# Attention, expert and ternary feed-forward kernel: fp32 scores in row groups, ternary weights by rounding, DMA transposes, new orders and zero matmuls

### What does this kernel compute?

```python
x = x + xattn0(layernorm(x), ctx)     # 16 heads of 16; scores = q.k + rel. position bias, softmax, .v, wo
x = x + moe(layernorm(x))             # router 256x8, top 1 of 8 experts (256x256), times its probability
x = x + xattn1(layernorm(x), ctx, ctx)  # with biases on q, k, v, o; scores / 4; no position bias
x = x + ffn(layernorm(x))
def ffn(x):
    h = bitlinear(x, w_fc) + gate * (x @ v.T @ fast_b.T @ u.T)   # w_fc 1024x256
    r = maximum(h, 0)
    return bitlinear(r * r, w_proj)                              # w_proj 256x1024
def bitlinear(x, w):
    scale = clip(mean(abs(w), axis=1, keepdims=True), 1e-5)
    return x @ (clip(round(w / scale), -1, 1) * scale).T
```

### What does the change do?

- Scores: queries and keys stay fp32 in SBUF; each pair of heads takes 32 rows, so that four pairs stand in four row groups with a PSUM bank each; maxima are subtracted by a later matmul. The scale groups of both attention layers and all stores and loads of queries and keys go. For the maxima there are bf16 queries and keys.
- Bias lines are stored with heads side by side, in fp32 for the scores and bf16 for the maxima, and read back in long rows.
- Ternary weights: ScalarE multiplies by the inverse scale and adds 1.5 x 2^23; VectorE clips the low 16 bits to -1 and 1. DMA transposes on the SyncE queue turn them and the side matrix.
- Every PSUM tile has a home bank in a table (HOMES), and all five order lists are new.
- FILL names pieces ahead of which TensorE runs matmuls of zeros (128x512 bf16), 25 in all.

```diff
-RING = ["r0", "r1", "r2", "r3"]
-BANKS = ["tp", "at", "pj", "nd"] + RING
-TILE_BANKS = ["pj", "nd"]
+NBANKS = 8
...
+HOMES = {}
+for _text in """
+    ea0 7 4 | eb0 0 6 | ea1 3 1 | eb1 1 5 | m0 0417 4063 | c0 5 3 | c1 5 5 | c2 7 0 | c3 7 1 | pa 6 7 | pb 2 2 | bl 7
+    x0 3 6 | q0 2 0 | t0 5 3 | s0 2376 0416 | w0 7 0 | d0 3 0 | v0 3 3 | x1 1 6 | h 5 3 | x2 7 6 | q1 2 6 | t1 7 1
+    s1 1540 7341 | w1 5 0 | d1 4 1 | v1 6 3 | x3 4 3 | l 6 2 | ka0 7 | va0 2 | sa 4 | g0 5 | f0 2 | ka1 2 | r0 7 0
+    o0 26 56 | g 6 3 | g1 4 | b 5 4 | ea2 4 0 | eb2 0 7 | ea3 6 2 | eb3 5 5 | f1 3 | m1 7132 3276 | va1 0 | r1 0 6
+    o1 03 47 | sr 0
+""".replace("\n", "|").split("|"):
...
+FILL = {
+    ("ka0", 0): 2, ("bl", 0): 5, ("m0", 0): 2, ("m0", 1): 3, ("sa", 0): 3, ("g0", 0): 1, ("f1", 0): 4,
+    ("w1", 0): 1, ("x3", 0): 3, ("o1", 1): 1,
 }
...
+def turn(name, c, k=0):
+
+    bank, order = HOMES[name, c][k], ORDERS["pe"]
+    earlier = sum(HOMES.get(piece, []).count(bank) for piece in order[:order.index((name, c))])
+    return earlier + HOMES[name, c][:k].count(bank)
...
+        kbh = 2 * [sb("kbh", [P, KT, S, 2 * PJ], BF16)]
+        kbs = [sb(f"kbs{l}", [P, KT, 2, S]) for l in range(2)]
         vb = [sb(f"vb{l}", [P, NP, 2 * DH]) for l in range(2)]
...
-            def queries_out(l):
-
-                def piece(c):
-                    sp.wait_ge(freed["pj"], use("pj", f"q{l}", c, 1))
-                    sp.dma_start(qd[l, c].rearrange("a (m p) t -> p (a m) t", p=P), qhl[:, :, cols(c)]).then_inc(q_stored[l][c], 16)
-                return piece
-
-            def queries_in(l):
-
-                def piece(c):
-                    sp.wait_ge(q_stored[l][c], 16)
-                    for n, part in enumerate((0, 0, 1)):
-                        sp.dma_start(qs[l][n * 2 * DH:(n + 1) * 2 * DH, :, cols(c)],
-                                     qd[l, c, part].rearrange("(a p) t -> p a t", a=NP)).then_inc(qs_ready[l][c], 16)
-                return piece
...
             def bias_keys(c):
 
-                sp.wait_ge(lines_stored, 16)
+                sp.wait_ge(lines_stored, 48)
                 sp.wait_ge(zeroed, 1)
                 for tile, rows in enumerate((P, TB - P)):
-                    src = bass.AP(ld.tensor, tile * P, [[1, rows], [NL, H], [1, S]])
-                    sp.dma_start(bmax[0:rows, tile].rearrange("p (h s) -> p h s", h=H), src).then_inc(bmax_loaded, 16)
+                    src = bass.AP(ld16.tensor, tile * P * H, [[H, rows], [1, S * H]])
+                    sp.dma_start(bmax[0:rows, tile].rearrange("p s h -> p (s h)"), src).then_inc(bmax_loaded, 16)
 
             def bias_tokens(c):
 
-                sp.wait_ge(lines_stored, 16)
+                sp.wait_ge(lines_stored, 48)
                 for half in range(2):
-                    src = bass.AP(ld.tensor, half * NL, [[1, S], [2 * NL, 3 * NP], [1, TB]])
-                    sp.dma_start(bst[half * S:(half + 1) * S].rearrange("p a n t -> p (a n) t"), src).then_inc(bst_loaded, 16)
+                    src = bass.AP(ld32.tensor, half * NL * NP, [[NP, S], [1, TB * NP]])
+                    sp.dma_start(bst[half * S:(half + 1) * S].rearrange("p t n -> p (t n)"), src).then_inc(bst_loaded, 16)
+
+            def ternary_in(half):
+
+                def piece(c):
+                    n = FT // 2
+                    ms = slice(half * n, (half + 1) * n)
+                    sp.wait_ge(tfn_ready, half + 1)
+                    sp.dma_start_transpose(tfc[:, ms].rearrange("p m k c -> p (m k) c"),
+                                           flat(tfn[:, ms])).then_inc(tfc_turned, 16)
+                return piece
+
+            def ternary_out(k):
+                def piece(c):
+                    sp.wait_ge(tpn_ready, k + 1)
+                    sp.dma_start_transpose(tpj[:, k], tpn[:, k]).then_inc(tpj_turned, 16)
+                return piece
+
+            def side_out(c):
...
+            def rounded_in(c):
+
+                act.wait_ge(inverses_set, 1)
+                act.wait_ge(abs_sums, KT + FT)
+                for m in range(FT):
+                    act.activation(wfc_s[:, m], wfc_s[:, m], ACT.Identity, scale=sfcr[:, m:m + 1],
+                                   bias=magic[:]).then_inc(fc_rounded, 1)
+
+            def rounded_out(c):
+                act.wait_ge(inverses_set, 1)
+                act.wait_ge(abs_sums, KT + FT)
                 for k in range(KT):
-                    act.wait_ge(ready["tp"], use("tp", "tf", c, k + 1))
-                    act.activation(tfc[:, k], bank["tp"][:].bitcast(BF16), ACT.Copy).then_inc(freed["tp"], 1)
...
-                        dve.wait_ge(below_ready, m + 1)
-                        dve.scalar_tensor_tensor(tern[:, m], w[:, m], high[:, m:m + 1], below[:, m],
-                                                 ALU.is_gt, ALU.subtract).then_inc(done, 1)
+            def ternary(w, tern, half, rounded, done):
+
+                def piece(c):
+                    ms = half_of(tern, half)
+                    dve.wait_ge(rounded, ms[-1] + 1)
+                    own = slice(ms[0], ms[-1] + 1)
+                    low16 = flat(w[:, own]).bitcast(I16).rearrange("p (n two) -> p n two", two=2)[:, :, 0]
+                    dve.tensor_scalar(flat(tern[:, own]), low16, 1.0, -1.0, ALU.min, ALU.max).then_inc(done, 1)
                 return piece
 
...
-                def after():
-                    dve.tensor_scalar(kh[l], kraw[l][:], sc[:, g, C_K:C_K + 1], None, ALU.mult).then_inc(k_split[l], 1)
-                    if l == 0:
-                        dve.tensor_tensor(sexp[:, l:l + 1], inv[:, g, C_Q:C_Q + 1], inv[:, g, C_K:C_K + 1], ALU.mult)
-                        at = chain.did(dve.tensor_tensor(small[:, 4:5], sc[:, g, C_Q:C_Q + 1], sc[:, g, C_K:C_K + 1], ALU.mult))
-                    else:
-                        dve.scalar_tensor_tensor(sexp[:, l:l + 1], inv[:, g, C_Q:C_Q + 1], float(DH) ** -0.5, inv[:, g, C_K:C_K + 1],
-                                                 ALU.mult, ALU.mult)
-                        at = chain.did(dve.tensor_scalar(bqs[:], bq_s, sc[:, g, C_Q:C_Q + 1], None, ALU.mult))
-                    dve.wait_ge(k_split[l], 1)
-                    dve.scalar_tensor_tensor(kl[l], kraw[l][:], sc[:, g, C_K:C_K + 1], kh[l], ALU.mult,
-                                             ALU.subtract).then_inc(k_split[l], 1)
-                    chain.upto(at)
-                    if l == 0:
-                        link(dve.tensor_scalar(identq[:], ident, small[:, 4:5], None, ALU.mult))
-
-                    dve.engine_nop().then_inc(scales_set[l], 1)
-                return scales(g, maxima, after)
 
...
+            def queries(c):
+                dve.wait_ge(q32_ready[0], c + 1)
+                dve.tensor_copy(q16[0][:, :, cols(c)],
+                                psum("q0", c)[:].rearrange("p (k t) -> p k t", k=KT)).then_inc(emptied("q0", c)[0], 1)
...
+            def free(name, c, k=0):
+
+                if turn(name, c, k):
+                    pe.wait_ge(freed[HOMES[name, c][k]], turn(name, c, k))
+                if k == 0:
+                    for _ in range(FILL.get((name, c), 0)):
+                        if not filling:
+                            filling.add(name)
+                            pe.wait_ge(zeros_set, 1)
+                        pe.matmul(psum(name, c)[:], zeros[:, 0:P], zeros[:], start=True, stop=True)
 
...
+            def scores(l):
+
+                def piece(c):
+                    for r in range(PJ):
+                        free(f"s{l}", c, r)
                     if c == 0:
                         pe.wait_ge(kbs_ready[l], 1)
-                        if l == 0:
-                            pe.wait_ge(sel_ready, 1)
-                    pe.wait_ge(freed["at"], use("at", f"t{l}", c, 1))
-                    pe.wait_ge(qs_ready[l][c], 48)
+                    if l == 0:
+                        pe.wait_ge(q32_ready[l], c + 1)
+                    else:
+                        pe.wait_ge(*emptied("q1", c))
+                    for m in range(KT):
+                        for r in range(PJ):
+                            rows = slice(32 * r, 32 * r + 32)
+                            pe.matmul(psum(f"s{l}", c, r)[:, m * W:(m + 1) * W], kbs[l][rows, m].rearrange("p h s -> p (h s)"),
+                                      q32[l][rows, m, cols(c)], start=m == 0, stop=False, skip_group_check=True)
                     if biased(l, c):
                         pe.wait_ge(bst_loaded, 32)
-                    for j in range(2 * half, 2 * half + 2):
-                        b_ = RING[j]
-                        free(b_, f"{SCORES[half]}{l}", c)
-                        for h in range(2):
-                            pr = 2 * j + h
-                            dst = bank[b_][:, h * W:(h + 1) * W]
-                            pe.matmul(dst, kbs[l][:, pr].rearrange("p c s -> p (c s)"), qs[l][:, pr, cols(c)],
-                                      start=True, stop=False)
```

(141 more changed lines are left out.)

752 lines of the change are left out of this document (322 added, 430 removed).

### What does the profiler show before the change?

How to read it: one execution, slowest core, us unless ns; L and a number is a source line. 1 busy time by engine, 2 the same in 40 slices (tenths; PEclk the granted TensorE clock), 3 DMA queues, 4 the chain that set the end, 5 groups by cost and what they waited for, 6 DMA issues and landing times. The chain is left out here.

```text
span 156.9 us, 2239 instructions; the slowest of 8 cores (145.6 to 156.9 us)
## 1 busy us (share of the span) xinstructions
PE 116.0 (74%) x740; PEld 72.7 (46%) x741; DVE 107.9 (69%) x253; ACT 68.2 (43%) x135; POOL 66.3 (42%) x83
## 2 busy tenths in 40 slices
PE   0088367455987997977988980498698997899881
PEld 0066135213833784533434430264444756788660
DVE  0365486870336777976599999988682778449984
ACT  3201879922703365423304600112573763599620
POOL 8200330500099368043480997201006962159740
PEclk9999969955555599996899997559999999999999
DMA  3999996888576000000000040002340000000011
GB/s 78 253 295 329 284 273 164 120 175 185 98 154 163 0 2 0 4 0 0 0 0 0 8 96 13 0 0 67 100 150 21 0 0 4 0 0 4 0 67 67
DMA packets 16542, 12.45 MB, mean 79 GB/s; under 512 B 9068, under 2 KB 15124, under 8 KB 16148
## 3 DMA queue, kind: packets, MB, share of 16 engines
q1 hardware_dynamic: 16340, 12.06, 30.1%
q10 hardware_dynamic: 192, 0.26, 0.9%
HBM read 10.59 MB, written 1.73 MB: 78 GB/s over the span
## 5 line engine op out<-in xcount | busy, mean ns | idle before, releaser
L488 POOL TENSOR_TENSOR rstd<-ve,neghalf 128x2 f32<-128x2 f32 x8 | 5.7, 707 | 40.2 <-DVE ve L916 40.2
L1204 PE MATMUL ps_tp<-con_s,xn 128*128 128x128 f32 x32 | 7.0, 341 | 11.9 <-DVE xn L923 11.9
L645 ACT ACTIVATE prob<-ps_r,sexp 128x512 f32<-128x512 f32 x16 | 10.3, 687 | 11.0 <-PE ps_r L1276 10.5
L519 POOL TENSOR_SCALAR tfc<-wfc_s,sfcn 128x256 bf16<-128x256 f32 x8 | 8.9, 1124 | 13.7 <-DVE sfcn L1073 13.7
L1153 PE MATMUL ps_r<-ewh,xh 128*128 128x512 f16 x32 | 12.7, 396 | 0.8 <-DVE x L1032 0.8
L923 DVE TENSOR_SCALAR xn<-x,mv,rstd 128x256 f32<-128x256 f32 x16 | 10.5, 698 | 3.6 <-POOL rstd L488 3.6
L1153 PE MATMUL ps_r<-ewh,xl 128*128 128x512 f16 x32 | 12.6, 395 | 0.0
L1153 PE MATMUL ps_r<-ewl,xh 128*128 128x512 f16 x32 | 12.6, 395 | 0.0
L1271 PE MATMUL ps_r<-qs,kbs 96*128 96x256 f16 x32 | 9.5, 314 | 3.5 <-DMA qs<-q_parts 3.4
L954 DVE TENSOR_REDUCE mx<-ps_r 128x8 bf16<-128x512 f32 x16 | 10.2, 682 | 1.8 <-PE ps_r L1153 1.3
L1204 PEld LDWEIGHTS ps_tp<-con_s,xn 128*128 128x128 f32 x32 | 4.1, 168 | 14.7 <-issue 12.6
(11 more groups left out here) (227 smaller groups left out, 323.9 us busy)
## 6 DMA issues: line engine op xcount, KB each, us to landing
ew_s<-ew SPq DMA_DIRECT2D x1, 2048.0 KB, 13.7
qs<-q_parts SPq DMA_DIRECT2D x12, 128.0 KB, 3.1
wp_s<-wp SPq DMA_DIRECT2D x1, 1024.0 KB, 16.1
wfc_s<-wfc SPq DMA_DIRECT2D x1, 1024.0 KB, 8.7
wvo_s<-wvo SPq DMA_DIRECT2D x2, 512.0 KB, 9.0
q_parts<-q SPq DMA_DIRECT2D x4, 256.0 KB, 3.7
bst<-bias_lines SPq DMA_DIRECT2D x2, 480.0 KB, 11.3
x<-x SPq DMA_DIRECT2D x2, 256.0 KB, 9.4
```

Source lines behind the costliest of these rows:

```text
L519: pool.tensor_scalar(dst[:, m], w[:, m], low[:, m:m + 1], None, ALU.is_lt).then_inc(done, 1)
L645: act.activation(prob[l][:, 2 * j:2 * j + 2, cols(c)], bank[b_][:].rearrange("p (a t) -> p a t", a=2), ACT.Exp, scale=sexp[:, l:l + 1]).th ...
L1204: last = pe.transpose(bank["tp"][:, k * W + ii * P:k * W + (ii + 1) * P], xn[n][:, first_tile(c) + ii, k * P:(k + 1) * P], ident)
```

### How long did it take before?

| what | value |
|---|---|
| time, median of 3 runs | 154.95 us (151.78 to 156.66) |
| profiled execution, span of its slowest core | 156.9 us (no time of its own is listed; the nearest of the three is 156.66) |
| spans of its eight cores | 145.6 to 156.9 us |
| busy: TensorE, VectorE, ScalarE, GpSimd | 116.0, 107.9, 68.2, 66.3 us |
| DMA | 16542 packets, 12.45 MB, 9068 packets under 512 B |

### What was predicted before the run?

No single engine bounds it: VectorE from about 88 to 100 us, TensorE at the low clock from 35 to 55. 155 - 7 - 2 - 6 - 3.4 - 2 + 2 = 136.6, less 2.6 for the start: 134 us, range 126 to 143.

### What happened to the run time?

The kernel now needs 9.3% less time.

The changed kernel takes 139.09 us (median of 4 runs, 136.95 to 140.4) where the kernel before takes 153.41 us. The ratio is 0.907, 95% interval 0.885 to 0.930: faster. When it was run again beside the experiments it took 137.63 us (136.88 to 138.79) against 153.98 us, ratio 0.908 (0.892 to 0.923). From here on times, median cores, mean clocks and ratios are those of undisturbed runs: runs in which neither die was over 1% longer than the other at a lower clock, and which lay within 1.5% of the fastest of their kernel. By these the change took the kernel from 152.1 to 137.9 us. The experiments were run in three sets, and the kernel before ran in each: 152.1, 155.2 and 153.9 us. Small differences between sets are therefore not safe. Rows of the changed kernel come from its profile in the first set.

The account below looks back on a forecast made before the run.

Parts of the forecast that it names:

- Ternary and scaling: VectorE, 88 to 100 us: thresholds fall from 9.5 to 2.6 us, some 7 saved; dropped key scaling saves about 2.
- Clock: TensorE, 35 to 55 us, slowest core: zero matmuls and fewer holes may keep 2.4 GHz; up to 8 us, 6 taken.
- Query trips: Query parts no longer go through DRAM, so TensorE's 3.4 us wait for them goes.
- Transposes: Ahead of the feed-forward part: ternary transposes move from TensorE to DMA, 1.02 us ScalarE copies go; 2 us saved.
- the way to 158 us by transposes over 12 us each: DMA transposes, one after another, hold up the hidden layer by some 20 us; slower given 0.04.
- fp32 scores: Attention scores: no dearer if four row groups run side by side; fp32 bias and doubled query evictions cost about 2 us.
- Shorter start: Start of the kernel: larger DMA packets for the bias and none for queries save some 2.6 us.

Follow-up runs that it names:

- rounding alone: Kernel before with only the ternary weights made by ScalarE rounding and four VectorE clips, transposes left on TensorE: 149.3 us, ratio 0.987 (0.965 to 1.010).

### Why was the prediction right, and which terms were mis-sized?

The forecast was 134 us, with 126 to 143, from 155; measured were 139.1 us from 153.4. The direction and the range hold. Of the 21 us that were forecast 14 came, and the terms do not match one by one, so part of the agreement is luck.

The main cause that the runs show is that the ternary thresholds left VectorE and GpSimd. Put back into the changed kernel they cost 8.6 us, or 6.7 us when each kernel is set against the kernel before in its own set of runs, of a gain of 14.2. The experts' stage, where they stood, took 36.4 us before and 30.3 after. The rest of the gain, 5.6 to 7.5 us, came with the new scores, the new bias lines, the missing trips through DRAM, the new orders and the zero matmuls together; of these only the zero matmuls are priced, at about 1.5 us. The way of queries through DRAM, put back ahead of the new scores, costs 18.6 us, more than the whole change gained. So that run shows that the new order has no room for the trips; it does not show what their removal gained, since in the old order TensorE waited only 3.4 us for them.

- **Ternary and scaling, forecast 7 and 2 us.** The size was near: the experts' stage fell by 6.1 us. The price behind it was wrong. I took 1.28 us as the work of a VectorE pass; with GpSimd's passes beside them cut to a few columns the eight 128x256 passes took 3.3 us in place of 9.7. They had waited for GpSimd. The new 128x1024 clip, which I priced at 1.28 us, shows the same, 0.68 us alone and 1.75 us beside GpSimd:

```profile
74.28 1.75 DVE L983 TENSOR_SCALAR tpn<-wp_s 128x1024 bf16<-128x1024 int16 x1
92.90 0.68 DVE L983 TENSOR_SCALAR tfn<-wfc_s 128x1024 bf16<-128x1024 int16 x1
```

  The Trainium skill, page "SBUF — State Buffer", section "SBUF: two separate sides", says that the two engines hold a shared pair of ports as an exclusive lock for a whole instruction when VectorE reads two SBUF tensors or runs in a two-port mode; this case's traces agree. The key scaling was not tried by itself; its last piece, 1.27 us in the kernel before, took 0.37 us with these short GpSimd passes, so it was in part the same wait.
- **Clock, forecast 6 us.** This term was too large, if the zero matmuls were to give it: without them the kernel takes 139.3 in place of 137.9 us. The mean clock did rise, from 0.941 to 0.972, and to 0.957 without them, so about half of the rise stands without the zero matmuls. The distance from the median to the slowest core shrank from 6.3 to 4.2 us. What brought that half is not shown; in the kernels in which TensorE waits longer it is lower, 0.919 with the trips back and 0.940 with the thresholds back. How the clock part and the part of the waits themselves split is not settled.
- **Query trips, forecast 3.4 us.** TensorE's 3.4 us wait for query parts was only what stayed after the old order had hidden the rest. Without trips the kernel with rounding alone gained nothing in the second layer (27.7 us either way), and over the whole its slowest core gained 2.3 us while its median core lost 3.3. The changed kernel's second attention layer takes 24.9 us, and 30.7 with trips. That the trips' removal is what made the new order possible is argued from this, not shown.
- **Transposes, forecast 2 us.** Whether this was gained is open. On the slowest core of the kernel before, TensorE's transposes and ScalarE's copies ran at 111 to 115 and 132 to 136 us, inside and at the end of the second attention layer's stage. Of that stage's gain of 3.6 us rounding alone gives 0.8; the other 2.8 belong to scores, transposes and orders together. The part after the last normalisation took 21.5 us before and 21.8 after. The DMA transposes landed in 3.1 to 4.7 us, so the way to 158 us by transposes over 12 us each did not come about.
- **fp32 scores, forecast 2 us of cost.** The bias part was near: 16 fp32 matmuls took 5.0 us in place of 3.2 for 24 bf16 ones. The rest of the term was too pessimistic. The scores, put at no change, fell: side by side in four row groups, as assumed, 64 fp32 matmuls of 32 rows took 4.6 us, less than the 32 fp16 ones (7.9 us on a core at the high clock, 9.5 us on the slowest). The subtraction of the maxima, which had no term, fell from 9.4 to 1.6 us. Together TensorE's three groups take 11.2 us in place of 22.1 (18.8 on the core at the high clock). How much of it reached the time is open, as no run puts the old scores back; rounding alone took the second attention layer from 28.5 to 27.7 us, and the change to 24.9. The Trainium skill, page "TensorEngine Tiling (Array Packing)", section "Key Properties", says that tiles work independently and can multiply in parallel; 64 matmuls of 400 ns each in 4.6 us agree.
- **Shorter start, forecast 2.6 us.** No row stood behind this size. The first stage did get shorter, from 63.2 to 55.5 us, and by some 4 us or more against the cores of the kernel before that had kept a high clock (59.4 to 61.4 us). That larger packets did it is not shown; rounding alone brought 59.2 us. What I had not seen coming is that TensorE waits 1.8 to 6.7 us, by core, for the fp32 bias tokens. With those loads first this wait is gone and the first stage takes 55.7 us, as the wait for the next load (0.4 to 2.8 us) and a lower mean clock (0.956) take its place. The start is bound by the loads together.

### What carries over to other kernels?

Before a pass is priced from its row, look at what GpSimd does in the same microseconds: when a 128x256 pass costs as much as a 128x1024 one (1.28 us both), the row is likely to show a wait. A small wait for a round trip may be only what a careful order could not hide: here the wait was 3.4 us, and a trip put back into a tighter order cost 18.6. Where one DMA wait stands in a stretch in which the DMA engines are fully busy, moving that load alone may only bring up the next, as it did here. And when row groups are priced, count every matmul that the new layout makes smaller: here the subtraction of the maxima gained more than the scores.

### What did the runs show of the hardware that was not expected?

- Even passes of eight columns wait for GpSimd. In the changed kernel, VectorE, slowest core:

```profile
59.81 0.37 DVE L906 SCALAR_TENSOR_TENSOR eq<-lg,neg_min,con_s 128x8 f32<-128x8 f32 x2
...
63.15 1.88 DVE L906 SCALAR_TENSOR_TENSOR eq<-lg,neg_min,con_s 128x8 f32<-128x8 f32 x2
```

  and GpSimd, which was idle at 59.8 us:

```profile
62.91 2.09 POOL L466 TENSOR_TENSOR kbh<-kraw,con_s 128x512 bf16<-128x512 f32 x2 [4.26 <-issue]
```

  The same two passes take 0.37 us alone and 1.88 us beside it.
- TensorE can stay at the low level while it is busy: 16.45 of 20 us (35 to 55 us) on the slowest core before, at 0.50 throughout, and 9.40 of 10 us at 0.50 on the slowest core with rounding alone. Of the kernel before, cores 1, 2 and 5 kept 1.00 in the same 20 us; core 1:

```profile
35.00:55.00 20.00, 16.38 (x166) 10.81 (x164) 15.45 (x51) 11.34 (x22) 15.06 (x17) 1.00 0.51 89
```

  What ends such a stretch was not found.
